# A graph-network kernel on one core: bias, judgement, clears and a small transfer moved to other engines and other places

## The edit

The bias is added by VectorE, one group of 7 tiles in each of the first seven steps of the last window, ahead of that step's one-hots. In `update_nodes` GpSimd no longer adds it (in the regular case); it waits for VectorE's first scaling, and then makes the clears and the row of indices of the last stage ahead of the clear of `acc`. The judging matmul stands behind the last projection and the two VectorE instructions that read it behind the last reduction. ScalarE's queue writes and reads back `z`; SyncE's queue begins at once with the blocks' loads.

```diff
@@ -153,6 +153,7 @@
             prepare(nc, sem, m, x, W, b, src, dst)
             window_sums(nc, sem, m, src, dst)
         m["acc"] = sb("acc", [P, 2, NP])
+        m["square"], m["z_tiles"], m["iota64"] = sb("square", [4 * RT, ER // 2, SQ], FP16), sb("z_tiles", [ST, P]), sb("iota64_i", [P, D], I32)
         update_nodes(nc, sem, m, True)
         irregular = nc.values_load(m["irregular"][0:1, 0:1], min_val=0, max_val=8 * P)
         with nc.If(irregular > 0):
@@ -824,8 +825,11 @@
                     dve.wait_ge(g_steps, u + 1)
                     nc.vector.tensor_tensor(m["sums"][:, bass.ds(u, 1), 0:H1], g_parts[:, 0:H1].unsqueeze(1), g_parts[:, H1:2 * H1].unsqueeze(1), ALU.add).then_inc(g_added, 1)
 
-                def one_hots(t, u=None, q=None):
+                def one_hots(t, u=None, q=None, bias=False):
                     for i in range(WT):
+                        if bias and i < T // TG:
+                            xs = m["xs"][:, i * TG:(i + 1) * TG, :]
+                            nc.vector.tensor_tensor(xs, xs, m["bias"][:].unsqueeze(1).to_broadcast([P, TG, D]), ALU.add)
                         if u is not None and i == 0:
                             group_hot(u, q)
                         dve.wait_ge(squared, t * WT + (i + 1 + WS))
@@ -849,7 +853,7 @@
                     for q in range(QG):
                         one_hots(u * QG + (q + 2), u, q)
                 one_hots(NW - 2)
-                one_hots(NW - 1)
+                one_hots(NW - 1, bias=True)
                 judge_starts()
                 add_parts(GT)
 
@@ -991,8 +995,7 @@
 
         acc = m["acc"]
         et = sb("et", [P, ER, SB, SJ, F2])
-        square = sb("square", [4 * RT, ER // 2, SQ], FP16)
-        iota_i = sb("iota64_i", [P, D], I32)
+        square, z_tiles, iota_i = m["square"], m["z_tiles"], m["iota64"]
         iota = sb("iota64", [P, D])
         rel = m["rel"]
 
@@ -1000,7 +1003,6 @@
         zrest = sb("zrest", [P, 3, ST])
         zstep = sb("zstep", [P, 2, ST])
         z_turned = sb("z_turned", [T, P])
-        z_tiles = sb("z_tiles", [ST, P])
         flat = m["sums"][:].rearrange("p t f -> p (t f)")
         hot_dst = flat[:, 0:EH * SK * 2 * SW].rearrange("p (b j a w) -> p b j a w", j=SK, a=2, w=SW)
         at_lo = EH * SK * 2 * SW
@@ -1013,9 +1015,9 @@
         ps_z = [ps(f"ps_z{i}") for i in range(2)]
         ps_both = [ps(f"ps_both{i}") for i in range(2)]
         ps_acc, ps_turn = [k[:, 0:256] for k in ps_both], [k[:, 256:512] for k in ps_both]
-        consts, z_split, rel_masked = (sem("b_" + k) for k in ("consts", "z_split", "rel_masked"))
+        z_split, rel_masked = (sem("b_" + k) for k in ("z_split", "rel_masked"))
         z_turns, z_steps, z_moved = (sem("b_" + k) for k in ("z_turns", "z_steps", "z_moved"))
-        rest, h_scaled, square_zero, placed = sem("b_rest"), sem("b_h_scaled"), sem("b_square_zero"), sem("b_placed")
+        rest, h_scaled, placed = sem("b_rest"), sem("b_h_scaled"), sem("b_placed")
         part_out, part_turned = sem("b_part_out"), sem("b_part_turned")
         edges_in = [sem(f"b_edges_in{k}") for k in range(ER)]
         squares_in = [sem(f"b_squares_in{k}") for k in range(ER)]
@@ -1044,13 +1046,6 @@
             @block.sync
             def _(sp):
                 sp.sem_inc(summed, ER)
-                sp.wait_ge(z_steps, 1)
-                sp.dma_start(m["z_flat_dram"].rearrange("(t p) -> t p", p=P), z_turned[:]).then_inc(z_moved, 16)
-                sp.wait_ge(z_moved, 16)
-                sp.wait_ge(square_zero, 1)
-                sp.dma_start(z_tiles[:, 0:SL], m["z_flat_dram"][0:N].rearrange("(t l) -> t l", l=SL)).then_inc(z_moved, 16)
-                sp.wait_ge(square_zero, 2)
-
                 def load(s, r):
                     sp.wait_ge(summed, s + 1)
                     for k in range(2):
@@ -1124,6 +1119,10 @@
             def _(act):
                 act.sem_inc(z_spread, 2)
                 act.sem_inc(part_turned, 2)
+                act.wait_ge(z_steps, 1)
+                act.dma_start(m["z_flat_dram"].rearrange("(t p) -> t p", p=P), z_turned[:]).then_inc(z_moved, 16)
+                act.wait_ge(z_moved, 16)
+                act.dma_start(z_tiles[:, 0:SL], m["z_flat_dram"][0:N].rearrange("(t l) -> t l", l=SL)).then_inc(z_moved, 16)
 
                 def one_hot(s, r):
                     act.wait_ge(squared, s + 1)
@@ -1149,7 +1148,6 @@
                 dve.sem_inc(z_ready, 2)
                 dve.wait_ge(z_turns, 1)
                 nc.vector.tensor_copy(z_turned[:], ps_turn[0][0:T, 0:P]).then_inc(z_steps, 1)
-                dve.wait_ge(consts, 1)
                 nc.vector.tensor_copy(iota[:], iota_i[:]).then_inc(z_steps, 1)
                 dve.wait_ge(z_turns, 2)
                 nc.vector.tensor_tensor(zrest[:, 0, :], ps_turn[1][:, 0:ST], m["far"][:], ALU.add).then_inc(z_steps, 1)
@@ -1209,9 +1207,6 @@
 
             @block.gpsimd
             def _(pool):
-                nc.gpsimd.iota(iota_i[:], [[1, D]], base=0, channel_multiplier=0).then_inc(consts, 1)
-                nc.gpsimd.memset(z_tiles[:], 0.0).then_inc(square_zero, 1)
-                nc.gpsimd.memset(square[:].rearrange("p r e -> p (r e)").bitcast(F32), 0.0).then_inc(square_zero, 1)
                 nc.gpsimd.affine_select(out=rel[:, SN - 1, :, :], in_=rel[:, SN - 1, :, :], compare_op=ALU.is_ge, fill=-1.0,
                                         base=-SO, pattern=[[SH, SB], [1, SJ]], channel_multiplier=SJ).then_inc(rel_masked, 1)
 
@@ -1337,15 +1332,12 @@
 
                 nc.vector.reduce_sum(counted[:, 0:1], m["bad"][:], AX.X).then_inc(deg_summed, 1)
                 nc.vector.reduce_sum(counted[:, 1:2], m["deg"][:], AX.X).then_inc(deg_summed, 1)
-                dve.wait_ge(deg_total, 1)
-                nc.vector.tensor_scalar(lost[:, 0:1], ps_judge[:, 1:2], float(E), None, ALU.not_equal).then_inc(judged, 1)
-                dve.wait_ge(judged, 1)
-                nc.vector.tensor_tensor(m["irregular"][:], ps_judge[:, 0:1], lost[:, 0:1], ALU.add)
 
             def center(g):
                 tiles = slice(g * TG, (g + 1) * TG)
                 dve.wait_ge(projected, g + 1)
-                dve.wait_ge(with_bias, g + 1)
+                if not judge:
+                    dve.wait_ge(with_bias, g + 1)
                 nc.vector.tensor_tensor(m["xs"][:, tiles, :], m["xs"][:, tiles, :], psY[g % 2][:, 0:TG, :], ALU.add).then_inc(x_updated, 1)
                 dve.wait_ge(x_updated, g + 1)
                 nc.vector.reduce_sum(total[:, tiles], m["xs"][:, tiles, :], AX.X).then_inc(x_summed, 1)
@@ -1365,6 +1357,11 @@
                 if g >= 1:
                     reduce(g - 1)
             reduce(G - 1)
+            if judge:
+                dve.wait_ge(deg_total, 1)
+                nc.vector.tensor_scalar(lost[:, 0:1], ps_judge[:, 1:2], float(E), None, ALU.not_equal).then_inc(judged, 1)
+                dve.wait_ge(judged, 1)
+                nc.vector.tensor_tensor(m["irregular"][:], ps_judge[:, 0:1], lost[:, 0:1], ALU.add)
             dve.wait_ge(root, 1)
             nc.vector.reciprocal(rstd, total).then_inc(root_inv, 1)
             dve.wait_ge(root_inv, 1)
@@ -1384,10 +1381,6 @@
                     last = nc.tensor.matmul(psY[g % 2][:, k, :], catT[:, g % 2, k, :], m["W"][:], start=True, stop=True)
                 last.then_inc(projected, 1)
 
-            if judge:
-                pe.wait_ge(deg_summed, 2)
-                pe.wait_ge(ones_set, 1)
-                nc.tensor.matmul(ps_judge[:], ones[:], counted[:], start=True, stop=True).then_inc(deg_total, 1)
             for g in range(G):
                 pe.wait_ge(n_scaled, g + 1)
                 pe.wait_ge(h_copied, g + 1)
@@ -1399,6 +1392,10 @@
                 if g >= 1:
                     project(g - 1)
             project(G - 1)
+            if judge:
+                pe.wait_ge(deg_summed, 2)
+                pe.wait_ge(ones_set, 1)
+                nc.tensor.matmul(ps_judge[:], ones[:], counted[:], start=True, stop=True).then_inc(deg_total, 1)
 
         @block.scalar
         def _(act):
@@ -1429,9 +1426,15 @@
         @block.gpsimd
         def _(pool):
             nc.gpsimd.memset(ones[:], 1.0).then_inc(ones_set, 1)
-            for g in range(G):
-                x = m["xs"][:, g * TG:(g + 1) * TG, :]
-                nc.gpsimd.tensor_tensor(x, x, m["bias"][:].unsqueeze(1).to_broadcast([P, TG, D]), ALU.add).then_inc(with_bias, 1)
+            if judge:
+                pool.wait_ge(n_scaled, 1)
+                nc.gpsimd.memset(m["z_tiles"][:], 0.0)
+                nc.gpsimd.memset(m["square"][:].rearrange("p r e -> p (r e)").bitcast(F32), 0.0)
+                nc.gpsimd.iota(m["iota64"][:], [[1, D]], base=0, channel_multiplier=0)
+            else:
+                for g in range(G):
+                    x = m["xs"][:, g * TG:(g + 1) * TG, :]
+                    nc.gpsimd.tensor_tensor(x, x, m["bias"][:].unsqueeze(1).to_broadcast([P, TG, D]), ALU.add).then_inc(with_bias, 1)
```

## The computation

```python
def _L0_gnn_ref(h, src, dst, W, b):
    summed = jax.ops.segment_sum(h[src], dst, num_segments=N_NODES)
    deg = jax.ops.segment_sum(jnp.ones((src.shape[0],), h.dtype), dst, num_segments=N_NODES)
    h_N = summed / jnp.maximum(deg, 1.0)[:, None]
    return jnp.concatenate([h, h_N], axis=1) @ W + b

def _L1_gnn_ref(z, e, src, dst):
    zmax = jnp.max(z, axis=-1, keepdims=True)
    q = GAMMA * zmax[src] * e[:, 1, :] + e[:, 0, :]
    sum_q = jax.ops.segment_sum(q, dst, num_segments=n)
    sum_ac = jax.ops.segment_sum(e[:, 1, :], dst, num_segments=n)
    z_new = BETA * z + (1.0 - BETA) * sum_q / (sum_ac + 1e-06)
    return jnp.where(deg[:, None] > 0, z_new, z)

h = jnp.maximum(_layernorm(x, axis=-1), 0.0)
x = x + _L0_gnn_ref(h, src, dst, W, b)
h = jnp.maximum(_layernorm(x, axis=-1), 0.0)
x = x + _L1_gnn_ref(h, src, dst, edge_attr)
```

## Where the time went without the edit

| what | before |
|---|---|
| median of 3 runs | 1087.0 us (1080.29 to 1087.15) |
| the profiled execution: time, span | 1078.72 us, 1076.9 us |
| TensorE, VectorE, ScalarE, GpSimd busy | 90%, 78%, 75%, 49% of the span |
| 600 to 610 us (end of `window_sums`): TensorE, VectorE busy | 9.84, 8.45 of 10 us |
| 635 to 672 us (`update_nodes`): TensorE, VectorE busy | 18.63, 29.84 of 37 us |
| granted TensorE clock in that stretch | 0.73 |
| 800 to 1000 us (`block_sums`): TensorE busy, DMA share, rate | 199.20 of 200 us, 0.95, 305 GB/s |
| GpSimd: bias, 7 instructions (L1434) | 632.78 to 641.97 us, mean 1354 ns |
| ScalarE: copies of `h` in `update_nodes`, 7 (L1408) | 633.01 to 636.38 us |
| VectorE: first and last instruction of `update_nodes` | 632.76 us, 670.95 us |
| VectorE: last part of `z` ready (L1164) | 679.14 us |
| SyncE's queue: `z` written (L1048), read back (L1051), first `square` load issued | 673.56, 675.36, 675.74 us |

### Its profile

How to read it: one execution, slowest core, us unless ns; L and a number is a source line. 1 busy time by engine, 2 the same in 40 slices (tenths; PEclk the granted TensorE clock), 3 DMA queues, 4 the chain that set the end, 5 groups by cost and what they waited for, 6 DMA issues and landing times. The chain is left out here.

```text
span 1076.9 us, 44973 instructions
## 1 busy us (share of the span) xinstructions
PE 965.3 (90%) x14477; PEld 751.4 (70%) x14477; DVE 840.5 (78%) x3103; ACT 805.4 (75%) x1229; POOL 525.2 (49%) x679
## 2 busy tenths in 40 slices
PE   1378999999999999999999956699999999999996
PEld 1146777777777777777777746467777777777776
DVE  8797889898888888888888867556666666666657
ACT  2566888888888888888888835467777777777754
POOL 5357767677666666666763042622222222222227
PEclk9999999999999999999999978699999999999999
DMA  8162212122121211122211200889999999999942
GB/s 207 40 100 46 48 40 44 42 42 43 41 43 39 44 40 43 40 43 42 43 40 28 65 19 2 255 259 306 306 304 305 306 301 308 302 303 305 304 154 60
DMA packets 156539, 142.75 MB, mean 133 GB/s; under 512 B 36780, under 2 KB 148677, under 8 KB 156401
## 3 DMA queue, kind: packets, MB, share of 16 engines
q1 hardware_dynamic: 140721, 119.56, 36.1%
q0 software_dynamic: 12560, 21.10, 9.4%
q10 hardware_dynamic: 3220, 1.61, 0.7%
HBM read 134.45 MB, written 7.78 MB: 132 GB/s over the span
## 5 line engine op out<-in xcount | busy, mean ns | idle before, releaser
L753 POOL DMA_INDIRECT g_rows<-h_dram,g_src x360 | 348.9, 969 | 162.0 <-issue 109.7
L836 DVE TENSOR_SCALAR hot_key<-iota,w_keys 128x294 bf16<-128x294 f16 (+4 forms) x1600 | 412.0, 325 | 12.2 <-DVE w_keys L832 0.4
L901 PE MATMUL ps_counts<-hot_key,hot_src 128*128 128x294 bf16 (+3 forms) x2240 | 299.8, 273 | 11.0 <-issue 10.5
L963 ACT CAST counts<-ps_counts 128x784 f16<-128x784 f32 x320 | 261.2, 816 | 32.3 <-PE ps_counts L901 30.1
L952 ACT ACTIVATE hot_src<-ps_wsq 128x640 bf16<-128x640 f32 x320 | 226.3, 707 | 67.0 <-DVE w_keys L832 46.6
L876 PE MATMUL ps_sums<-h,counts 128*128 128x194 bf16 x1960 | 253.9, 246 | 0.6 <-ACT parts L940 0.6
L1131 ACT ACTIVATE sums<-ps_square,low_bias 128x1024 f16<-128x1024 f32 x202 | 225.5, 1117 | 18.2 <-PE ps_square L1081 13.5
L901 PEld LDWEIGHTS ps_counts<-hot_key,hot_src 128*128 128x128 bf16 x2240 | 192.2, 98 | 59.0 <-issue 21.1
L1228 POOL TENSOR_TENSOR sums<-sums,zsrc 128x128 f32<-128x128 f32 x202 | 82.3, 408 | 273.2 <-DVE zsrc L1170 273.2
L876 PEld LDWEIGHTS ps_sums<-h,counts 128*128 128x128 f16 x1960 | 165.7, 97 | 39.6 <-ACT counts L963 0.8
L1089 PEld LDWEIGHTS ps_z<-zpart,sums 128*128 128x128 f16 x4848 | 139.2, 96 | 47.5 <-issue 42.5
(11 more groups left out here) (227 smaller groups left out, 792.4 us busy)
## 6 DMA issues: line engine op xcount, KB each, us to landing
et<-in_edge_attr_2x_dram SPq DMA_DIRECT2D x202, 512.0 KB, 4.7
square<-lows_dram SPq DMA_DIRECT2D x404, 5.0 KB
g_rows<-h_dram,g_src POOLq DMA_INDIRECT x360
w_rows<-rows_dram SPq DMA_DIRECT2D x320, 10.0 KB
h_dram<-h POOLq DMA_DIRECT2D x7, 339.5 KB, 8.0
lows_dram<-lows SPq DMA_DIRECT2D x5, 402.8 KB
rows_dram<-rows SPq DMA_DIRECT2D x4, 402.8 KB
out_dram<-tmp SPq DMA_DIRECT2D x3, 512.0 KB
```

Of the source, the lines that this page charges most:

```text
L753: pool.indirect_dma_start(g_rows[:, q % 2, c, :], None, m["h3_dram"], bass.IndirectOffsetOnAxis(g_src[:, q, c:c + 1].bitcast(U32), 0)).the ...
L836: last = nc.vector.tensor_scalar(hot_key[:, i % OS, AT[j]:AT[j + 1]], iota[:, lo * T:hi * T], float(i % KM * KS), keys[:, i % 2, j:j + 1], ...
L901: last = nc.tensor.matmul(ps_counts[i % BS][:, b, (lo - b * WB) * T:(hi - b * WB) * T], hot_src[:, i % OS, j, :], hot_key[:, i % OS, at:at ...
L963: nc.scalar.copy(counts[:, half, :, i * WD:(i + 1) * WD].rearrange("p c (b d) -> p c b d", b=2), ps_counts[i % BS][:, :, 0:WB * T].rearran ...
```

## Forecast, written ahead of the run

Bounds: TensorE in the last windows, VectorE close behind; scalings and judging matmul, then VectorE, in the node update; TensorE in the last stage. Cost 2.6, gains 9.8 less 0.3 and 1.5 sum to -8.4 us: 1078.6 us, between 1071 and 1085.

## Measured

The edit saved 0.66% of the run time.

| what | before | after |
|---|---|---|
| median, lowest and highest of 20 runs | 1087.16 us (1077.32 to 1091.71) | 1075.32 us (1071.74 to 1087.13) |
| the profiled execution: time, span | 1078.72 us, 1076.9 us | 1074.52 us, 1072.4 us |
| ratio after to before, 95% interval | | 0.9934 (0.9907 to 0.9962) |

The kernel became 0.66% faster (0.38 to 0.93%), some 7 us.

A forecast was written before the change was run, and what follows sets the result against it.

The forecast's parts named there:

- the step at the last stage: Start of the last stage: one-hots start over 3 us earlier, z gets slower beside 512 KB loads; 1.5 us gained.
- The node update: Scalings take 0.62 us each, transposes follow the first; first addition to `xs` near 639.5 instead of 649.30 us, 9.8 us gained.
- the judgement at the end: End of the node update: the judging moved there takes back 0.3 us of the 9.8 us gained.
- The bias in the last window: Seven steps of the last window: VectorE's bias additions lengthen each by 0.42 us; about 2.6 us remain as cost.
- The forecast's way to be slower: Last stage: `z` queues behind eight attribute loads, 13.7 us at 305 GB/s, giving about 1090 us; chance of slower 0.06.
- a shift of the stage's start reaches the end: Last stage: TensorE is held 99.6% busy, so an earlier or later start moves the end too.

## Review

### Why the prediction was right, but for the step at the last stage

The measured outcome is some 7 us of 1087 us (ratio 0.9934, interval 0.9907 to 0.9962), and its main cause is the shorter node update: from VectorE's copy of the degrees to the end of its last instruction on `z` it fell from 38.19 us to 28.36 us. Forecast were 1078.6 us, 8.4 us less than before, a range of 1071 to 1085 us, and a change within 1% as the likeliest; the measured median of 1075.32 us lies in the range, and a change of 0.66% is within 1%.

- The node update. The forecast was that the first addition to `xs` would come 9.8 us earlier and that the judgement at the end would cost 0.3 us. Measured were 10.06 us and 0.23 us. Two waits stood ahead of the transposes, VectorE's slow scalings and the judging matmul behind them: with the judgement alone put back ahead the update took 31.74 us, with the bias alone put back on GpSimd 32.33 us, against 28.36 us in the changed kernel and 38.19 us in the kernel before. So either move alone takes some 6 us off, and both together 9.83 us, less than the sum, as the two waits overlap. That GpSimd's two-input additions were what slowed VectorE is shown by the scalings: 8.54 us for seven beside them, in the kernel before and with the bias put back, and 3.84 us beside GpSimd's clears. Two short VectorE instructions on the degrees, ahead of the scalings, also took 1.01 and 0.68 us beside GpSimd's additions and 0.19 and 0.12 us in the changed kernel, some 1.3 us more that the forecast did not name. On the scalings the Trainium skill agrees in the page GPSIMD Engine Reference, section Specifications: GpSimd's SBUF interfaces are shared with VectorE, with contention where a VectorE instruction has two inputs in SBUF, as these scalings have.

- The bias in the last window. The forecast counted 0.42 us a step and 2.6 us in all; the direction was right and the size was off. The measured step grew from 1.63 to 1.84 us, and the window by 1.43 us. The forecast added the whole duration of 0.62 us and a gap of 0.03 us to the step; but neighbouring VectorE instructions overlap in the trace. An addition begins 0.09 us before the one-hots ahead of it end, and from its start to the next instruction only 0.54 us pass, so it adds 0.45 us; less the wait of 0.23 us that is the 0.21 us measured, to rounding. With the bias put back on GpSimd the 1.43 us were gone again.

- The start of the last stage. The forecast counted 1.5 us gained, because the rows of the one-hots, which picking (the matmuls that take each edge's `z` by a one-hot) waited for, would be loaded over 3 us earlier, and the slower `z` would take only part of it back. This step failed. In the changed kernel `z` was read back 10.26 us after its first transpose instead of 4.15 us, picking began 2.58 us later and not earlier, and from the first transpose of `z` to the end of the span it took 405.58 us against 404.11 us before. That the stage lost is not shown, as two more traces with the same last stage took 404.00 and 405.39 us; that the 1.5 us were not gained is. `z` was slow in all three traces, 8.44 to 10.26 us from transpose to transpose. The attribute loads of 512 KB, in flight beside it, are what did it: with all loads held until `z` was back it took 3.83 us on the same queue of ScalarE, and with only the small row loads beside it 4.01 us.

  The forecast's way to be slower, `z` queued behind all eight loads for 13.7 us, did not come in full either: 9.5 us for both transfers lie between that and the 3.4 us before. The Trainium skill, page DMA: Bandwidth & Descriptors, section Queues, rings and completion order, says that each DMA engine takes turns between the queues it has work for, a packet at a time; by that `z` would share the engines with the loads instead of standing behind them. The trace agrees only so far that `z` did not stand behind all eight: the read of `z` issued at 671.44 us was in by 677.08 us, only 1.15 us after SyncE's queue had issued the last of its eight attribute loads, at 675.93 us. But from the read's issue to 674.6 us only SyncE's queue moved packets, 1.12 MB or some two loads, and all packets of `z` moved from then to 676.0 us; with the loads held they had moved within 1.3 us of the issue. So of the 4.02 us by which the read was longer (5.64 us instead of 1.62 us) 2.3 us passed before its first packet, 0.95 us while its packets moved, and 0.76 us between its last packet and the transpose that waits for it. Four attribute loads had been issued ahead of the read; whether `z` stood behind these or waited for a turn as long as two loads, no run tells. The same section says that a transfer's semaphore lands only after every earlier write of that engine, over all its queues; the 0.76 us behind the last packet fit that.

- Nor is an early picking a gain by itself. With the row loads alone sent ahead, picking began 6.26 us after the first transpose of `z` instead of 12.52 us, and the time from that transpose to the end was still 405.93 us. The attributes then came in one late burst, and TensorE stood 3.86 us where it needs the rows of the ninth and tenth blocks, issued behind that burst on the same queue. The forecast took for granted that a shift of the stage's start reaches the end, as TensorE is busy 99.6% of its middle; for the first blocks, whose loads compete, that does not hold. Of the 6.6 us lost behind the picking (399.67 us to the end instead of 393.06 us) this wait is 3.9 us, and the step behind it, run at a granted clock of 0.50, another 1.1 us; the rest was not traced.

The sum of the terms read from the two traces is 1.43 - 10.06 + 0.23 + 0.01 + 2.58 - 1.11 = -6.92 us; the forecast's was -8.4 us. That these lie so near each other is in part luck: the bias was put 1.2 us too dear and the last stage 3.0 us too cheap. That the median came out 3.3 us below the forecast all the same goes with TensorE's clock in the node update (last section), which no step of the forecast has. What made the 1.11 us that the blocks won back was not traced further.

### What to carry to other kernels

Where a stage begins with a chain of small steps, look for every wait that stands in front of the first heavy one: here there were two that overlapped, either one removed gave some 6 us, both together 10 us. A small transfer on the critical path should not share the DMA engines with bulk loads that nobody needs yet; a queue of its own did not shield it here: 512 KB loads in flight made two 24 KB transfers, 3.1 to 3.4 us without them, take 7.7 to 9.5 us in three traces. And when bulk loads are held back for it, their backlog moves to where the next small loads queue behind them, so judge by the time to the end of the stage and not by its first instruction.

### What the runs showed of the hardware

TensorE's clock in the node update makes a further 8 us between executions of one and the same update. The kernel with all loads held until `z` was back differs from the changed one only behind the update, and yet its update after the first addition to `xs` took 29.98 us against 21.88 us. Windows of that stretch, for the changed kernel (stretch, us, then busy time and count of TensorE, its weight loads, VectorE, ScalarE, GpSimd, granted clock, DMA share, GB/s):

```profile
643.09:664.97 21.88, 13.26 (x121) 12.95 (x119) 20.99 (x41) 12.51 (x20) 6.91 (x1) 0.85 0.00 1
```

and for the kernel with the loads held:

```profile
644.23:674.21 29.98, 24.94 (x121) 24.72 (x119) 21.45 (x41) 12.44 (x20) 5.57 (x1) 0.50 0.00 1
```

In the second stretch the granted clock is 0.50, which is 1.2 of 2.4 GHz, from end to end, though TensorE is busy 24.94 of 29.98 us; seven transposes take 1.70 us there instead of 0.94 us, and the groups of seven tiles follow one another at 4.37 us instead of 2.9 us. In both kernels TensorE had stood idle for 3.26 us ahead of the transposes and had run the first 14 of them in 3.25 us; then the first projection took 1.75 us in the changed kernel and 3.09 us in the other. The kernel with only the row loads early took 29.98 us at 0.50 as well; the kernel before, the changed one and the two with one move of the node update undone took 21.43 to 21.88 us at 0.81 to 0.87. The mean granted clock of the whole execution is 0.966 and 0.967 in the two long traces and 0.977 to 0.981 in the other four, and it goes with the time wherever there is no trace: over the 20 runs of the changed kernel it is 0.980 to 0.982 in the eleven of 1071.74 to 1075.80 us and 0.966 to 0.971 in the nine of 1081.14 to 1087.13 us, and over 13 runs of the kernel before 0.975 to 0.979 in the six up to 1080.54 us and 0.965 to 0.967 in the seven from 1087.11 us. That it is the same stretch there was not traced. What lets the clock rise in one execution and not in the next, and whether the change alters how often it does, stays open.
